# Attention with three buffers of probabilities and scores three graphs ahead, in a four-layer graph network on eight cores

### Which function is being tuned?

```python
# x [64, 128, 384], adj [64, 128, 128], all float32
def attention(h, bias, Wq, Wk, Wv, bv, Wo, bo):
    q, k, v = h @ Wq.T, h @ Wk.T, h @ Wv.T + bv     # split into 12 heads of 32
    a = einsum('bnhd,bmhd->bhnm', q, k) * 384 ** -0.5 + bias
    a = where(all(a == 0, axis=-1, keepdims=True), -inf, a)
    p = nan_to_num(softmax(a, axis=-1))
    return einsum('bhnm,bmhd->bnhd', p, v).reshape(B, N, 384) @ Wo.T + bo

h = maximum(layernorm(x), 0); x = x + attention(h, 2 * adj, ...)   # early pass
h = maximum(layernorm(x), 0); x = x + digcn(h, adj, ...)           # one convolution
h = maximum(layernorm(x), 0); x = x + digcn(h, adj, ...)           # two in a row
h = maximum(layernorm(x), 0); x = x + attention(h, adj, ...)       # late pass
```

### What does the change do?

`probs` and the row statistics get three buffers in place of two (`AHEAD = 3`), and the scores are made three graphs ahead; the values are still projected two ahead, in three buffers in place of six. The scores of a pass's third graph and the first chunk of k of the second group come in front of step 0, the other two chunks of k in step 0. The orders on VectorE and ScalarE follow this. GpSimd normalises all chunks of the last graph. The copy of one chunk of the transposed probabilities fewer is VectorE's, and the rounding and splitting of weight 6 go from step 3 to step 5.

```diff
-SPLIT_IN_STEP = {0: 3, 1: 4, 2: 5, 3: 6, 9: 7, ...
+SPLIT_IN_STEP = {0: 3, 1: 4, 2: 5, 5: 6, 9: 7, ...
-PROBS_BY_VECTOR = ((5, 1), (6, 0), (6, 1), (6, 2), (7, 1), (7, 2))
-VALUES = 6
+PROBS_BY_VECTOR = ((5, 1), (6, 0), (6, 2), (7, 0), (7, 2))
+AHEAD, VALUES_AHEAD = 3, 2
+VALUES = 3
-        probs = sb("probs", [128, 2, HEADS, NODES])
+        probs = sb("probs", [128, AHEAD, HEADS, NODES])
...
 # TensorE, start_attention
                 for m in range(1, CHUNKS):
                     project_q(n, m)
+                scores(a0 + 2)
+                project_k(n, 0)
 # TensorE, attention_step
-                if t + 2 < GRAPHS:
+                if t + VALUES_AHEAD < GRAPHS:
                     transpose_probs(a, 0)
-                    scores(a + 2)
+                    if 0 < t < GRAPHS - AHEAD:
+                        scores(a + AHEAD)
                     transpose_probs(a, 1)
                     transpose_probs(a, 2)
                     if t > 0:
                         project_out(a - 1)
-                    project_v(a + 2)
-                    if t == 1:
+                    project_v(a + VALUES_AHEAD)
+                    if t == 0:
+                        scores(a + AHEAD)
                         project_k(n, 1)
+                        project_k(n, 2)
                     weigh_values(a, 0)
                     weigh_values(a, 1)
                     weigh_values(a, 2)
-                    if t < 2:
-                        project_k(n, 2 * t)
                     return
 # ScalarE, start_attention
                     exponentials(a0, 2)
+                    keep_q(n, 0)
                     exponentials(a0 + 1, 0)
-                    keep_q(n, 0)
+                keep_q(n, 1)
                 exponentials(a0 + 1, 1)
-                keep_q(n, 1)
+                keep_q(n, 2)
                 exponentials(a0 + 1, 2)
-                keep_q(n, 2)
 # ScalarE, attention_step (new order)
+                if t == 0:
+                    keep_probsT(a, 1)
+                    keep_probsT(a, 2)
+                    exponentials(a + 2, 0)
+                    exponentials(a + 2, 1)
+                    if u in SPLIT_IN_STEP:
+                        round_weight(SPLIT_IN_STEP[u])
+                    exponentials(a + 2, 2)
+                    exponentials(a + 3, 0)
+                    return
...
+                round_headsT(a - 1)
+                if t + VALUES_AHEAD < GRAPHS:
+                    exponentials(a + 2, 1)
+                keep_probsT(a, 1)
...
+                keep_probsT(a, 2)
+                if t + VALUES_AHEAD < GRAPHS:
+                    exponentials(a + 2, 2)
+                if t + AHEAD < GRAPHS:
+                    exponentials(a + 3, 0)
 # GpSimd, normalise_probs
-                for m in range(CHUNKS if a % GRAPHS < GRAPHS - 1 else 1):
+                for m in range(CHUNKS):
 # VectorE, add_bias
-                if a % GRAPHS >= 2:
-                    dve.wait_ge(probsT_made, CHUNKS * (a - 2) + m + 1)
+                if a % GRAPHS >= AHEAD:
+                    dve.wait_ge(probsT_made, CHUNKS * (a - AHEAD) + m + 1)
 # VectorE, start_attention, end
-                invert_sums(a0)
                 find_abs(a0 + 1, 2)
+                add_bias(a0 + 2, 0)
+                find_abs(a0 + 2, 0)
+                keep_k(n, 0)
                 invert_sums(a0 + 1)
+                for m in range(1, CHUNKS):
+                    add_bias(a0 + 2, m)
+                    find_abs(a0 + 2, m)
 # VectorE, attention_step (new order, steps 1 to 4)
+                keep_probsT(a, 0)
+                split_headsT(a - 1)
+                if t + AHEAD < GRAPHS:
+                    invert_sums(a + 1)
...
+                if t + AHEAD < GRAPHS:
+                    add_bias(a + AHEAD, 0)
+                    find_abs(a + AHEAD, 0)
+                    add_bias(a + AHEAD, 1)
+                    find_abs(a + AHEAD, 1)
+                    add_bias(a + AHEAD, 2)
+                    keep_v(a + VALUES_AHEAD)
+                    find_abs(a + AHEAD, 2)
...
```

More of the change, by code:

```diff
@@ L46 @@
 SLOTS, RAW = 6, 2
-SPLIT_IN_STEP = {0: 3, 1: 4, 2: 5, 3: 6, 9: 7, 11: 8, 13: 9, 17: 10, 19: 11, 21: 12, 25: 13, 26: 14, 28: 15, 32: 16}
+SPLIT_IN_STEP = {0: 3, 1: 4, 2: 5, 5: 6, 9: 7, 11: 8, 13: 9, 17: 10, 19: 11, 21: 12, 25: 13, 26: 14, 28: 15, 32: 16}
 VECTORS = 5
-PROBS_BY_VECTOR = ((5, 1), (6, 0), (6, 1), (6, 2), (7, 1), (7, 2))
-VALUES = 6
+PROBS_BY_VECTOR = ((5, 1), (6, 0), (6, 2), (7, 0), (7, 2))
+AHEAD, VALUES_AHEAD = 3, 2
+VALUES = 3
 PARTS = 3
@@ L96, in build @@
         values = sb("values", [128, VALUES, FEATURES])
-        probs = sb("probs", [128, 2, HEADS, NODES])
+        probs = sb("probs", [128, AHEAD, HEADS, NODES])
         probsT = sb("probsT", [128, CHUNKS, PER_CHUNK, NODES])
[L99 to L103, removed]
+        neg_row_max = sb("neg_row_max", [128, AHEAD, HEADS])
+        row_abs = sb("row_abs", [128, AHEAD, HEADS])
+        row_sum = sb("row_sum", [128, AHEAD, HEADS])
+        inv_sum = sb("inv_sum", [128, AHEAD, HEADS])
+        inv_kept = sb("inv_kept", [128, AHEAD, HEADS])
         headsT_high = sb("headsT_high", [128, 2, CHUNKS, NODES], F32R)
@@ L147, in build @@
                              "k_kept_dve", "v_made", "v_kept"))
-        scores_made, scores_kept, abs_found, exp_done, sums_inverted, sums_guarded, probs_ready, last_probs_ready = (
+        scores_made, scores_kept, abs_found, exp_done, sums_inverted, sums_guarded, probs_ready = (
             sem(s) for s in ("scores_made", "scores_kept", "abs_found", "exp_done", "sums_inverted",
-                             "sums_guarded", "probs_ready", "last_probs_ready"))
+                             "sums_guarded", "probs_ready"))
         probsT_made, probsT_kept_act, probsT_kept_dve, headsT_made, headsT_rounded, headsT_kept = (
@@ L210, in uses_of_pair @@
             begin = ([("v", 0, 0), ("h", 1, 2), ("v", 1, 0)] if late else [("h", 1, 2), ("v", 0, 0), ("v", 1, 0)])
-            begin += [("q", 1, m) for m in range(CHUNKS)]
+            begin += [("q", 1, m) for m in range(CHUNKS)] + [("k", 1, 0)]
             steps = []
@@ L214, in uses_of_pair @@
                 steps += [("t", t, m) for m in range(CHUNKS)]
-                if t + 2 < GRAPHS:
-                    steps.append(("v", t + 2, 0))
-                steps += [("k", 1, m) for m in {0: (0,), 1: (1, 2)}.get(t, ())]
+                if t + VALUES_AHEAD < GRAPHS:
+                    steps.append(("v", t + VALUES_AHEAD, 0))
+                if t == 0:
+                    steps += [("k", 1, 1), ("k", 1, 2)]
             return first + begin + steps
@@ L474, in transpose_probs @@
             def transpose_probs(a, m):
[L475 to L478, removed]
+                pe.wait_ge(probs_ready, CHUNKS * a + m + 1)
                 wait_free(a // GRAPHS, "t", a % GRAPHS, m)
@@ L481, in transpose_probs @@
                     mm = pe.transpose(probsT_bank(a, m)[:, g * 128:(g + 1) * 128],
-                                      probs[:, a % 2, m * PER_CHUNK + g], ident)
+                                      probs[:, a % AHEAD, m * PER_CHUNK + g], ident)
                 mm.then_inc(probsT_made, 1)
@@ L745, in exponentials @@
                 for h in range(m * PER_CHUNK, (m + 1) * PER_CHUNK):
-                    ins = act.activation(probs[:, a % 2, h], probs[:, a % 2, h], ACT.Exp,
-                                         scale=-1.0, bias=neg_row_max[:, a % 2, h:h + 1], accum_out=row_sum[:, a % 2, h:h + 1])
+                    ins = act.activation(probs[:, a % AHEAD, h], probs[:, a % AHEAD, h], ACT.Exp,
+                                         scale=-1.0, bias=neg_row_max[:, a % AHEAD, h:h + 1], accum_out=row_sum[:, a % AHEAD, h:h + 1])
                 ins.then_inc(exp_done, 1)
@@ L794, in attention_step @@
                 keep_probsT(a, 0)
+                if t == 0:
+                    keep_probsT(a, 1)
[7 more added lines that the diff above has]
+                    return
+                if t + VALUES_AHEAD == GRAPHS - 1:
+                    round_headsT(a - 1)
+                    exponentials(a + 2, 1)
+                    keep_probsT(a, 2)
+                    normalise_of_step(u - 1)
+                    exponentials(a + 2, 2)
+                    if u in SPLIT_IN_STEP:
+                        round_weight(SPLIT_IN_STEP[u])
+                    return
+                round_headsT(a - 1)
+                if t + VALUES_AHEAD < GRAPHS:
+                    exponentials(a + 2, 1)
+                keep_probsT(a, 1)
                 if a == GRAPHS - 2:
                     keep_gT(0)
[L797 to L810, removed]
+                keep_probsT(a, 2)
+                if t + VALUES_AHEAD < GRAPHS:
+                    exponentials(a + 2, 2)
+                if t + AHEAD < GRAPHS:
+                    exponentials(a + 3, 0)
                 if u == FIRST_CONV - 1:
                     conv_exponentials(0)
[L813 to L817, removed]
```

(80 more changed lines are left out.)

### What did one profiled run look like?

How to read it: one execution, slowest core, us unless ns; L and a number is a source line. 1 busy time by engine, 2 the same in 40 slices (tenths; PEclk the granted TensorE clock), 3 DMA queues, 4 the chain that set the end, 5 groups by cost and what they waited for, 6 DMA issues and landing times.

```text
span 365.9 us, 7704 instructions; the slowest of 8 cores (363.5 to 365.9 us)
## 1 busy us (share of the span) xinstructions
PE 344.6 (94%) x2524; PEld 300.6 (82%) x2524; DVE 275.7 (75%) x1074; ACT 213.8 (58%) x722; POOL 175.3 (48%) x250
## 2 busy tenths in 40 slices
PE   4998899998999999999999999999999998999986
PEld 3887687887778899899989989998988776888864
DVE  3838766889867988777778776787863496769994
ACT  3456786998536255445555423654533489959871
POOL 3150457686733557645555531576621107526562
PEclk9999989999999999999999999999999999999999
DMA  6942028220200033040014022004002000000101
GB/s 177 243 134 66 2 49 126 66 67 2 66 0 2 1 69 105 2 114 18 0 26 149 1 58 73 3 1 109 0 2 64 0 4 0 2 24 23 46 22 66
DMA packets 13079, 18.12 MB, mean 50 GB/s; under 512 B 880, under 2 KB 13040, under 8 KB 13040
## 3 DMA queue, kind: packets, MB, share of 16 engines
q1 hardware_dynamic: 12896, 17.44, 18.0%
q10 hardware_dynamic: 144, 0.20, 0.1%
HBM read 16.06 MB, written 1.57 MB: 48 GB/s over the span
## 4 chain that ended last, share of the span: by engine, by line
PE 73%; ACT 11%; DVE 9%; issue 3%; POOL 2%; DMA 1%; POOLq 0%; DVEq 0%
PE bank L346 16%; PE bank L348 16%; PE bank L347 16%; ACT probs L746 6%; PE bank L608 4%; PE bank L623 4%; PE bank L621 4%; PE bank L481 4%; DVE probs L1111 3%; PE bank L495 2%; PE bank L460 2%; PE bank L598 2%; DVE row_abs L1121 2%; ACT probsT L755 1%; DMA x<-x_in 1%
## 5 line engine op out<-in xcount | busy, mean ns | idle before, releaser
L346 PE MATMUL bank<-weights_high,odd_high 128*128 128x384 f32 x240 | 82.5, 344 | 0.0
L348 PE MATMUL bank<-weights_high,odd_low 128*128 128x384 f32 x240 | 80.5, 335 | 0.0
L347 PE MATMUL bank<-weights_low,odd_high 128*128 128x384 f32 x240 | 80.5, 335 | 0.0
L746 ACT ACTIVATE probs<-probs,neg_row_max 128x128 f32<-128x128 f32 x192 | 74.7, 399 | 8.1 <-DVE row_abs L1121 8.1
L976 POOL TENSOR_TENSOR probs<-probs,inv_kept 128x512 f32<-128x512 f32 x44 | 45.6, 1063 | 64.8 <-DVE inv_kept L1129 64.7
L850 ACT ACTIVATE probsT<-bank,o_sum 128x384 f32<-128x384 f32 x24 | 13.9, 581 | 72.2 <-DVE bank L1288 72.2
L1111 DVE CUSTOM_DVE_ANT_0 probs<-adj,bank 128x128 f32<-128x128 f32 x192 | 43.3, 281 | 5.6 <-PE bank L460 5.6
L346 PEld LDWEIGHTS bank<-weights_high,odd_high 128*128 128x128 f32 x240 | 45.2, 188 | 0.2 <-issue 0.2
L347 PEld LDWEIGHTS bank<-weights_low,odd_high 128*128 128x128 f32 x240 | 45.2, 188 | 0.0
L348 PEld LDWEIGHTS bank<-weights_high,odd_low 128*128 128x128 f32 x240 | 45.1, 188 | 0.0
L1000 POOL TENSOR_SCALAR o_var_eps<-o_squares,denom_eps 128x1 f32<-128x1 f32 x24 | 6.4, 265 | 66.3 <-ACT probsT L850 66.3
(11 more groups left out here) (107 smaller groups left out, 820.4 us busy)
## 6 DMA issues: line engine op xcount, KB each, us to landing
weights<-weight SPq DMA_DIRECT2D x17, 576.0 KB, 5.5
vectors<-vector SPq DMA_DIRECT2D x19, 192.0 KB, 7.8
x<-x_in SPq DMA_DIRECT2D x8, 192.0 KB, 6.8
y_out<-x SPq DMA_DIRECT2D x8, 192.0 KB, 1.9
adj<-adj_in SPq DMA_DIRECT2D x2, 256.0 KB, 10.1
consts<-consts_in ACTq DMA_DIRECT2D x1, 192.0 KB, 4.4
```

Of the source, the lines that this page charges most:

```text
L346: pe.matmul(to, left_high, right_high, start=c == 0, stop=False)
L347: pe.matmul(to, left_high, right_low, start=False, stop=False)
L348: return pe.matmul(to, left_low, right_high, start=False, stop=c == CHUNKS - 1)
L746: ins = act.activation(probs[:, a % 2, h], probs[:, a % 2, h], ACT.Exp, scale=-1.0, bias=neg_row_max[:, a % 2, h:h + 1], accum_out=row_sum ...
```

### How long did it take before?

| What | Number |
|---|---|
| Time, median of 3 runs | 368.66 us (367.64 to 380.53) |
| The profiled execution: its own time | 368.13 us |
| Its span on the slowest core (all cores 363.5 to 365.9) | 365.9 us |
| TensorE matmul busy | 344.6 us, 94% |
| VectorE busy | 275.7 us, 75% |
| ScalarE busy | 213.8 us, 58% |
| GpSimd busy | 175.3 us, 48% |
| Chain that ended last, by engine | PE 73%, ACT 11%, DVE 9%, issue 3%, POOL 2%, DMA 1% |

### What happened to the run time?

The edit hardly moved the run time (-0.3%).

| | before | changed |
|---|---|---|
| Median, 21 runs each | 367.98 us | 366.79 us |
| Ratio to before, 95% interval | 1 | 0.997 (0.9958 to 0.9982) |
| Profiled execution, its own time | 368.13 us | 366.63 us |
| Its span on the slowest core | 365.9 us | 364.4 us |

A forecast was written before the change was run, and what follows sets the result against it. The prediction took TensorE to bound both attention passes, with ScalarE close behind. Gains of 1.4 (early start), 0.5 (70 to 80), 1.2 (late start) and 1.4 us (end) made 4.5 us: 368.66 to 364.2 us, range 359.5 to 369.0.

The forecast's parts named there:

- the forecast of 4.5 us: Both attention passes: the total gain claimed from filling TensorE's idle time, from 368.66 to 364.2 us.
- The scores and the chunk of k fill the idle time at the start, for 1.4 us in the early pass and 1.2 us in the late one: Start of both passes: work moved before step 0 wins about 1.4 of 2.70 us idle early, 1.2 of 1.97 late.
- 0.5 us around 70 to 80 us, as one rounding leaves a step in which ScalarE was full: Early pass, 70 to 80 us: one weight's rounding leaves a full ScalarE step, winning 0.5 us; TensorE lacked 0.99 us.
- 1.4 us at the end of the late pass, from the lead: Late pass end: last graph's exponentials end a step earlier, so transposes find probabilities ready, winning 1.4 of 1.89 us idle.
- GpSimd's three chunks: Last graph: GpSimd normalises all three chunks, 3.04 us, instead of one beside two on VectorE, but with a step of lead.
- The strongest way to the other side: VectorE waits before step 0, exposing 1.54 us of exponentials per pass and GpSimd's 3.04 us late: some 374.8 us.

### Why the forecast of 4.5 us came out as 1.1 us

**The main cause.** The kernel gains only at the end of the late pass, and what was moved to the starts of the passes is only moved. In what follows the early stage runs from the first score call of the early pass to the second mix of the convolutions, the late stage from the first score call of the late pass to the last matmul, step 5 begins with the transposes of graph 5, and the numbers are those of cores whose clock did not drop. The late stage fell from 72.8 to 71.1 us, nearly all of it in step 6 (6.2 to 4.5 us), because the last graph's exponentials end a step earlier; with them put back in step 6 and all else left as changed, the stage is 73.4 us. The score call that was made ahead left step 5, and step 5 got no shorter: 6.6 us with and without it in the late pass, 8.1 and 8.0 us in the early one. It had covered a chain between the other engines. In the early pass VectorE's moments of the next normalisation are part of that chain; with them put behind the split of the heads step 5 takes 7.0 us, the early stage falls from 89.6 to 88.7 us, below the 89.2 us of before, and the kernel takes 365.52 us.

**"The scores and the chunk of k fill the idle time at the start, for 1.4 us in the early pass and 1.2 us in the late one": wrong as a gain, and this is the step that failed.** Idle time was filled: up to the start of step 2 TensorE is idle 2.4 us where it was 3.1 us in the early pass, and 1.2 us where it was 2.2 us in the late one. But at that point the changed kernel is 0.2 us behind in the early pass and level in the late one, with one score call (0.88 us) done ahead. That call is owed until the step that no longer holds one, and part of the gap came back as a new wait of 0.43 us in step 1, where the scores of graph 4 stand behind VectorE, which is still reading those of graph 3:

```profile
55.00 0.45 PE L463 MATMUL bank<-kT,qT 32*128 32x128 f32 x5 [0.43 <-DVE neg_row_max L1119]
```

**Why the debt was not paid in step 5.** A score call is missing there, so 0.9 us should have been saved. In the late pass the step took 6.6 us with and without it. Between its first transposes and the output projection runs a chain (TensorE's transposes, ScalarE's copy of 0.58 us, its rounding of 0.48 us, VectorE's split of 0.55 us) that takes 2.4 us before and 2.5 us changed. Before, the score call filled TensorE during it. Now TensorE stands idle 0.46 us in front of the projection and 0.15 us within the transposes, and the twelve transposes, which now run in one piece, take about 0.4 us longer than in two. Putting the inversions of the sums behind the split moved the late stage by 0.1 us only, and a quarter fewer exponentials left the step at 6.6 us. So neither of these two holds the step, and the chain is what the traces leave; no run shortened it in the late pass. In the early pass one did. There the moments stand in front of the split in both kernels: TensorE waited 0.54 us for the split before, with the score call over it, and 1.41 us without. With the moments moved behind the split the wait is 0.47 us, and step 5, at 7.0 us, is 1.0 us shorter than before: there the debt is paid.

**"0.5 us around 70 to 80 us, as one rounding leaves a step in which ScalarE was full": wrong in sign.** Steps 2 to 4 of the early pass took 21.8 us in place of 21.4. The forecast counted the rounding (1.04 us) that leaves and not the chunk of exponentials (1.54 us) that comes: before, ScalarE had eight chunks in those three steps, now nine, which makes 0.5 us more. It was busy 20.0 of the 21.4 us before and is busy for all of the 21.8 us now. The count is an explanation and not a test of it: without one head in four the three steps took 20.1 us (changed) and 19.8 us (before), so most of the difference stays when ScalarE is lighter.

**"1.4 us at the end of the late pass, from the lead": right, in place and size.** From the start of step 5 to that of step 7, 12.8 us became 11.2 us, 1.6 us less. The sums of the last graph are inverted at 349.07 us, 0.3 us into step 6; before, 4.1 us into it. GpSimd's three chunks were hidden behind that lead, as forecast: with two of them back on VectorE the late stage is the same 71.1 us. The lead is needed for the gain, but the wait that it ended was not for GpSimd alone. Of the 1.70 us that TensorE stood in step 6 before, 0.52 us was for the last graph's normalised chunk and 1.18 us for VectorE, which was still at its work of the step before; now it stands 0.44 us in all, for VectorE. With the exponentials put back the wait for VectorE stays at 0.44 us, and that alone gains nothing: the step takes 6.4 us. Not foreseen was that the early pass gets nothing from the same lead. TensorE has a convolution's Gram product and left projection in that step there; before it waited 0.50 us in it, none of that for the last graph's probabilities, and now it waits 0.94 us for VectorE's copy.

**The strongest way to the other side**, a chunk of exponentials exposed in front of step 0 and GpSimd exposed at the end, did not happen. In the late pass TensorE waits 0.44 us in all within the first transposes (0.47 before), and at the end it does not wait for GpSimd at all.

**A rival that fell.** ScalarE as the engine that gives everything back: with a quarter of the exponentials left out under both kernels the early stages fell by 2.1 us (before) and 1.9 us (changed), so it does hold the pass back there; but the two kernels then stood level, 330.3 us each over the early stage, the convolutions and the late stage. So a lighter ScalarE gave the change nothing that the kernel before did not get as well. Part of the levelling is another thing: with fewer exponentials the kernel before has a start of the late pass that is 1.0 us shorter, so there was less of a gap to fill.

VectorE's part in the early pass is one of order and not of load: it is 75% busy in both kernels, and with the moments run 1.3 us later, behind the split, the early stage is 0.95 us shorter. The Trainium skill, in "TensorE: Matmul & The Clock Gate", section "Architectural detail: the array is 16× 32×32, not 1× 128×128", says that VectorE's and ScalarE's queues are strict FIFO. The trace agrees: the split started at 85.39 us, behind the moments, the output and the inversion, though its own input from ScalarE (rounding from 83.81 us, 0.48 us long) was there at 84.3 us. The output projection needed neither the moments nor the inversion; the output, which it did need, ended at 85.1 us.

### What carries over to other kernels?

Filling an idle gap with work taken from a later step is worth nothing by itself: look at the step the work is taken from, and ask whether it gets shorter there, or whether the work was covering a chain between other engines. In this kernel the deeper buffer paid at the end of the last pass, where the last graph's latency is bare, and not at the end of the first, where TensorE had other work. When work that covered a wait is moved, follow each in-order engine for what stands ahead of the thing that the bottleneck waits for: the moments stood there in both kernels, and without the score call over them they took 0.95 us.

### What did the runs show of the hardware?

TensorE's clock drops for one stretch after a short idle gap, on some cores of an execution and not on others. In the profiled execution of the changed kernel it falls at 86.3 us on core 0, right behind the wait of 1.4 us in step 5 (granted clock 0.72 over 84 to 90 us, which is one stretch at 1.2 in place of 2.4 GHz), and that core's early stage is 91.15 us against 89.64 us on cores without it. In the kernel before the same stood at 44 us, behind the gap at the start:

```profile
40.00:44.00 4.00, 2.48 (x33) 1.62 (x31) 1.96 (x13) 4.00 (x20) 2.81 (x3) 1.00 0.02 4
44.00:48.00 4.00, 3.79 (x15) 3.60 (x16) 3.93 (x26) 3.14 (x8) 3.89 (x5) 0.57 0.00 0
```

Each core of each execution is one record here. Of the changed kernel's records that count for the ratio, 24 of 152 have a mean clock below 0.9965; of the kernel with the moments behind the split, none of 40; of the kernel before, in the 29 runs beside the experiments, 67 of 232. As the time is that of the slowest core, one core is enough, and on a core that has it the wait of 1.4 us cost 1.5 us more than its own length. This may be how 0.95 us in the stage came with 1.6 us in the ratio (0.997 to 0.9926 of 368 us), but it was not tested by itself, and part of the 1.6 us is scatter. The kernel that has the inversions behind the split too, with stages within 0.1 us of these and a wait of 0.35 us in step 5, has such a clock in 7 of 48 records and a ratio of 0.9947, so the drops do not hang on the wait of 1.4 us alone. Over the records without a drop the median span is 364.0 us before, 362.8 us changed and 362.1 us with the moments behind the split: 1.2 us for the change and 0.7 us more for the order.

The same page of the Trainium skill, section "What's actually happening", names these two states and says that the choice between them follows how busy TensorE has been. The windows above show both, and less work ahead of the low one: 2.48 us of 4.00 busy before it.
